# Folding layer 1's modulation into its attention weights and taking the attention's values from the mixer's router product

## The edit

- The mixer's transposed rows leave bank 6 once, unmodulated, by one copy into h_next. Each sequence's modulation is folded into weights instead: GpSimd makes, per sequence, a combined matrix wvg of 136 columns (128 of the gated and modulated wvo, 8 of the modulated router weights).
- TensorE's router product of 8 columns becomes one of 136 columns with that matrix. Its first 128 columns are the attention's values; ScalarE copies them from bank 7 into h_all at the head of its next step (value_leaves). The last 8 columns are the logits; VectorE adds the shift's part (lgb) as it moves them.
- The values' bias does not depend on the row, and softmax weights sum to one. So it is added to x: a row per sequence is computed in steps 1 to 3, goes through DRAM (mod_rows) and is added by GpSimd (bias) once x is saved for the branch.
- The attention loses the value products, their eviction on VectorE and VectorE's two gated products per sequence. It reads the values from h_all. ScalarE folds the modulation into the query and key weights (wqk) for each sequence; the shift is in the evictions' bias (bqk).
- The product of Wv and Wo moves from the attention's first steps into mixer steps 1 and 2.
- SyncE issues the filling of the queues in DRAM one region per sequence, between the saves of x, and the load of w2 goes into h_next once the last keys are made.
- The branch (taken only if an expert keeps its rows) is adapted.

The core of the diff (semaphore names, the branch and the bookkeeping of counts are left out):

```diff
@@ -75,6 +75,10 @@
         self.wr = sb("wr", [P, NE])
+        self.wvo = sb("wvo", [P, D])
+        self.wvg = sb("wvg", [P, 2, D + NE])
+        self.lgb = sb("lgb", [P, NB, NE])
+        self.bqk = sb("bqk", [P, 2, NB])
         self.br = sb("br", [P, NE])
...
@@ -238,10 +249,21 @@
                 sp.dma_start(dst[:], a[key]).then_inc(S["aw_in"], 16)
-            for e in range(NE):
+            for b in range(NB):
+                sp.wait_ge(S[f"rows_in{b}"], 16)
+            sp.wait_ge(S["c_mod"], 7)
+            sp.dma_start(k.mod_rows[:, 0:D + NE], bias_rows).then_inc(S["r_out"], 16)
+            sp.wait_ge(S["r_out"], 32)
+            sp.dma_start(k.lgb[:], k.mod_rows[:, D:D + NE].rearrange("b (o e) -> o b e", o=1).broadcast_to([P, NB, NE])).then_inc(S["r_out"], 16)
+            sp.dma_start(k.queue[NE * REGION:, :].rearrange("(e p) r -> p e r", p=P), a["pad_rows"][:, NE:, :]).then_inc(S["pad_in"], 16)
+            for b in range(NB):
+                e = b
                 sp.dma_start(k.queue[e * REGION:(e + 1) * REGION, :].rearrange("(r p) w -> p r w", p=P),
                              a["pad_rows"][:, e, :].rearrange("p (o w) -> p o w", o=1).broadcast_to([P, REGION // P, ROW])).then_inc(S["pad_in"], 16)
-            sp.dma_start(k.queue[NE * REGION:, :].rearrange("(e p) r -> p e r", p=P), a["pad_rows"][:, NE:, :]).then_inc(S["pad_in"], 16)
+                wait(sp, "res_1", b + 1)
+                sp.dma_start(rows[:, b, RES_G, :], k.mod_rows[b:b + 1, 0:D].broadcast_to([P, D])).then_inc(S[f"rows_in{b}"], 16)
+                wait(sp, "o_x", NC * (b + 1))
+                sp.dma_start(k.x_keep[b], x[:, b * NC:(b + 1) * NC, :].rearrange("p c d -> p (c d)")).then_inc(S[f"x_kept{b}"], 16)
 
...
@@ -265,6 +287,12 @@
                     g_.tensor_tensor(hv(state_d[:]), hv(state[:]), bc3(ctot[:, (t // NC) % 2, 1, at:at + NH], NH, HD), ALU.mult).then_inc(S["s_sd"], 1)
+                if s == 3:
+                    fold(0)
+                if c == 0 and 1 <= b < NB:
+                    fold(b)
+                if c == 0 and 0 <= b - 2 < NB:
+                    bias(b - 2)
                 if b + 1 < NB and c == 3 and b >= -1:
...
@@ -316,6 +344,26 @@
 
+            def fold(b):
+                to = k.wvg[:, b % 2, :]
+                if b == 0:
+                    pool.wait_ge(S["c_mod"], 5)
+                if b >= 2:
+                    wait(pool, "o_w", seventh["out", NC * (b - 1) + 3] + 1)
+                g_.tensor_scalar(to[:, D:], gw[:], mod[:, 0, 4, b:b + 1], None, ALU.mult)
+                g_.tensor_tensor(to[:, 0:D], k.wvo[:], rows[:, b, GA1, :], ALU.mult).then_inc(S["w_fold"], 1)
+                wait(pool, "w_fold", 2 * b + 1)
+                g_.tensor_scalar(to[:, 0:D], to[:, 0:D], mod[:, 1, 1, b:b + 1], None, ALU.mult).then_inc(S["w_fold"], 1)
+
+            def bias(b):
+                pool.wait_ge(S[f"rows_in{b}"], 32)
+                pool.wait_ge(S[f"x_kept{b}"], 16)
+                wait(pool, "l2_xn", NC * (b + 1))
+                at = slice(b * NC, b * NC + NC)
+                g_.tensor_tensor(x[:, at, :], x[:, at, :], over_rows(rows[:, b, RES_G, :], NC), ALU.add).then_inc(S["x_bias"], 1)
+
+            k.bias = bias
+
             def set_up():
...
@@ -379,9 +427,16 @@
 
+            def value_leaves(s):
+                t = s - 4
+                wait(act, "o_r", seventh["out", s] + 1)
+                ac.activation(h_all[:, t // NC, (t % NC) * P:(t % NC) * P + P], bank[7][:, P:2 * P], ACT.Copy).then_inc(S["v_ev"], 1)
+
             def body(s, b, c, between=None):
...
                 front = 0 <= f < NB
+                if chunk(s - 5):
+                    value_leaves(s - 1)
                 if s == -5:
...
@@ -421,12 +476,7 @@
                         tb, at = t // NC, (t % NC) * P
-                        if t == 0:
-                            act.wait_ge(S["c_mod"], 3)
-                        ins = ac.activation(h_all[:, tb, at:at + P], bank[6][:, 3 * P:4 * P], ACT.Identity,
-                                            scale=mod[:, 0, 4, tb:tb + 1], bias=mod[:, 0, 3, tb:tb + 1])
-                        ins = ac.activation(k.h_next[:, tb, at:at + P], bank[6][:, 3 * P:4 * P], ACT.Identity,
-                                            scale=mod[:, 1, 1, tb:tb + 1], bias=mod[:, 1, 0, tb:tb + 1])
+                        ins = ac.activation(k.h_next[:, tb, at:at + P], bank[6][:, 3 * P:4 * P], ACT.Copy)
                     ins.then_inc(S["s_aev"], 1)
...
@@ -486,6 +536,12 @@
                     normed(b + 3)
+                if s == 1:
+                    wait(act, "o_w", seventh["set", s] + 1)
+                    ac.activation(wvT, bank[7][:, 0:P], ACT.Copy)
+                    ac.activation(bvT, bank[7][:, P:2 * P], ACT.Copy).then_inc(S["o_r"], 1)
+                if s == END - 1:
+                    value_leaves(s)
 
...
@@ -648,9 +704,23 @@
                         ins.then_inc(S["o_x"], 1)
+                    if s == 2:
+                        v.tensor_copy(k.wvo[:], bank[7][:, P:2 * P])
+                        v.tensor_tensor(bvo, bank[7][:, 2 * P:3 * P], k.bo[:], ALU.add).then_inc(S["c_mod"], 1)
+                        dve.wait_ge(S["c_mod"], 5)
+                    if s == 3:
+                        v.tensor_tensor(bias_rows[:, 0:D], bank[7][0:NB, P:2 * P], bvo[0:NB, :], ALU.add).then_inc(S["c_mod"], 1)
+                        v.tensor_copy(bias_rows[:, D:], bank[7][0:NB, 2 * P:2 * P + NE])
+                        v.tensor_scalar(k.bqk[:, 0, :], bank[7][:, 264:272], k.attn_b[:, 0:1], 0.125, ALU.add, ALU.mult)
+                        v.tensor_scalar(k.bqk[:, 1, :], bank[7][:, 272:280], k.attn_b[:, 1:2], None, ALU.add)
+                        dve.wait_ge(S["c_mod"], 6)
+                        v.tensor_tensor(bias_rows[:, 0:D], bias_rows[:, 0:D], rk[:, GA1, :], ALU.mult).then_inc(S["c_mod"], 1)
+                        dve.wait_ge(S["c_mod"], 7)
                     t = s - 4
                     if chunk(t):
-                        ins = v.tensor_copy(lg[:, t, :], bank[7][:, P:P + NE])
+                        if t == 0:
+                            dve.wait_ge(S["r_out"], 48)
+                        ins = v.tensor_tensor(lg[:, t, :], bank[7][:, 2 * P:2 * P + NE], k.lgb[:, t // NC, :], ALU.add)
                         ins.then_inc(S["o_r"], 1)
...
@@ -826,6 +898,7 @@
                 if front and c == 3:
+                    wait(pe, "v_ev", evicted)
                     wait(pe, "o_r", seventh["da", f])
...
@@ -861,9 +934,23 @@
                     between()
+                if s == 1:
+                    wait(pe, "o_r", seventh["set", s])
+                    pe.wait_ge(S["aw_in"], 16 * 11)
+                    t_.transpose(bank[7][:, 0:P], k.attn_w[:, 2, :], ident[:])
+                    t_.transpose(bank[7][:, P:2 * P], k.bv[:], ident[:]).then_inc(S["o_w"], 1)
                 if ("out", s) in seventh:
+                    wait(pe, "v_ev", evicted)
                     wait(pe, "o_r", seventh["out", s])
                     wait(pe, "s_aev", turned[s] + 1)
+                    if s == 2:
+                        t_.matmul(bank[7][:, P:2 * P], wvT, k.attn_w[:, 3, :], start=True, stop=True)
+                        t_.matmul(bank[7][:, 2 * P:3 * P], bvT, k.attn_w[:, 3, :], start=True, stop=True)
+                    if s == 3:
+                        t_.matmul(bank[7][0:NB, P:2 * P], mod[:, 1, 0, :], k.wvo[:], start=True, stop=True)
+                        t_.matmul(bank[7][0:NB, 2 * P:2 * P + NE], mod[:, 0, 3, :], gw[:], start=True, stop=True)
+                        for i in range(2):
+                            t_.matmul(bank[7][:, 264 + i * NB:264 + i * NB + NB], k.attn_w[:, i, :], mod[:, 1, 0, :], start=True, stop=True)
                     t = s - 2
...
@@ -871,7 +958,8 @@
                     if chunk(t):
-                        mm = t_.matmul(bank[7][:, P:P + NE], h_all[:, t // NC, (t % NC) * P:(t % NC) * P + P], gw[:], start=True, stop=True)
+                        wait(pe, "w_fold", 2 * (t // NC + 1))
+                        mm = t_.matmul(bank[7][:, P:2 * P + NE], k.h_next[:, t // NC, (t % NC) * P:(t % NC) * P + P], k.wvg[:, (t // NC) % 2, :], start=True, stop=True)
                     mm.then_inc(S["o_w"], 1)
...
@@ -1265,9 +1353,6 @@
             mixer_of["sync"](sp)
-            for b in range(NB):
-                wait(sp, "o_x", NC * (b + 1))
-                sp.dma_start(k.x_keep[b], x[:, b * NC:(b + 1) * NC, :].rearrange("p c d -> p (c d)")).then_inc(S[f"x_kept{b}"], 16)
             mixer_left(sp)
...
@@ -1280,6 +1365,7 @@
                 kept["together"](sp, "g_again")
+            filled(sp, ("k", NB - 1))
             sp.dma_start(w2, a["w2"]).then_inc(S["l_in"], 16)
...
@@ -1407,18 +1496,21 @@
                     ac.activation(pr[:, n % 3, :], bank[3 + n % 2][:], ACT.Exp, bias=nmx[:, n % 2:n % 2 + 1], accum_out=sm[:, n % 4:n % 4 + 1]).then_inc(S["sc_exp"], 1)
+                if c == 1 and seq(b + 2):
```

(96 more changed lines are left out.)

42 lines of the change are left out of this document (23 added, 19 removed).

## The computation

```python
mod = (silu(L0_c) @ L0_wmod).reshape(8, 6, 1, -1)             # sa, ca, ga, sb, cb, gb; |ga|, |gb| at least 0.25
h = layernorm(x) * (1 + ca) + sa
x = x + ga * (h + mamba2(h))                                  # the mixer
h = layernorm(x) * (1 + cb) + sb
x = x + gb * experts(h, top2(softmax(h @ gate_w.T)), kept)    # an expert counts only if its rows are at most 640

mod = (silu(L1_c) @ L1_wmod).reshape(8, 6, 1, -1)
h = layernorm(x) * (1 + ca) + sa                              # the attention, per sequence, one head
Q, K, V = h @ Wq.T + bq, h @ Wk.T + bk, h @ Wv.T + bv
x = x + ga * (softmax(Q @ K.T / 8) @ V @ Wo.T + bo)
h = layernorm(x) * (1 + cb) + sb
top_v, top_i = top_k(h @ Wr.T + br, 2)                        # 8 experts of 512 hidden units
x = x + gb * layernorm(h + sum_i softmax(top_v)_i * expert_i(h))
```

## The kernel as it stood

| | before |
|---|---|
| time, median of 3 runs | 571.14 us (570.80 to 571.38) |
| the profiled execution's own time | 570.72 us |
| its span in the profile | 568.9 us |
| PE busy | 509.0 us (89%) |
| PEld busy | 422.2 us (74%) |
| DVE busy | 439.9 us (77%) |
| ACT busy | 351.7 us (62%) |
| POOL busy | 282.6 us (50%) |
| mean granted clock of TensorE | 0.964 |

### Its profile

The page is one execution under the profiler, slowest core; times in us unless marked ns, Lnnn a source line. Parts: engine busy times, 40 slices in busy tenths (PEclk is TensorE's granted clock), DMA queues, the critical chain, the costliest instruction groups (busy, mean ns, idle before and its releaser), DMA issues.

```text
span 568.9 us, 13640 instructions
## 1 busy us (share of the span) xinstructions
PE 509.0 (89%) x3360; PEld 422.2 (74%) x3360; DVE 439.9 (77%) x1651; ACT 351.7 (62%) x944; POOL 282.6 (50%) x349
## 2 busy tenths in 40 slices
PE   5799999999999999888999999625999999999990
PEld 3477888888888888756777777515999999999630
DVE  3848898989898989977899999972666666666275
ACT  3988787787878594545566655412656665566354
POOL 2134363535353535410166666772767666676323
PEclk9989999999999999999999999956999999999996
DMA  8399999999400000005511111112222222222293
GB/s 273 91 295 173 168 170 170 163 173 170 107 21 2 19 20 2 18 20 192 154 44 39 40 39 40 49 52 53 67 70 71 67 74 68 63 78 63 86 276 111
DMA packets 76394, 54.77 MB, mean 96 GB/s; under 512 B 10524, under 2 KB 69408, under 8 KB 76184
## 3 DMA queue, kind: packets, MB, share of 16 engines
q1 hardware_dynamic: 70352, 43.39, 39.0%
q0 software_dynamic: 4320, 8.99, 4.7%
q10 hardware_dynamic: 1640, 1.45, 0.8%
HBM read 40.62 MB, written 31.58 MB: 127 GB/s over the span
## 4 chain that ended last, share of the span: by engine, by line
PE 64%; DVE 16%; issue 7%; ACT 6%; DMA 4%; POOL 2%; ACTq 1%; SPq 0%; DVEq 0%; POOLq 0%
PE bank L1917 12%; PE bank L1935 11%; PE bank L732 5%; PE bank L734 4%; PE bank L733 4%; PE bank L850 4%; DVE nmx L1544 2%; PE bank L779 2%; PE bank L871 2%; PE bank L790 2%; PE bank L857 2%; PE bank L842 2%; POOL queue L1327 2%; DMA arena<-in_conv_w 2%; PE bank L772 2%
## 5 line engine op out<-in xcount | busy, mean ns | idle before, releaser
L1369 POOL DMA_INDIRECT results<-arena x71 | 75.8, 1068 | 54.7 <-ACT arena L1465 49.8
L1917 PE MATMUL bank<-front,arena 128*128 128x128 f32 x568 | 78.3, 282 | 1.3 <-ACT front L1459 0.3
L1327 POOL DMA_INDIRECT queue<-arena,pos x64 | 63.1, 985 | 28.6 <-issue 13.8
L1935 PE MATMUL bank<-h_all,front 128*128 x568 | 75.2, 276 | 0.1
L297 POOL TENSOR_TENSOR arena<-arena,half_neg 128x1 f32<-128x1 f32 x32 | 19.7, 615 | 109.4 <-ACT arena L486 109.4
L1917 PEld LDWEIGHTS bank<-front,arena 128*128 128x128 f32 x568 | 70.6, 196 | 4.6 <-issue 3.2
L1935 PEld LDWEIGHTS bank<-h_all,front 128*128 128x128 f32 x568 | 69.1, 192 | 0.3 <-issue 0.3
L1694 DVE COPY arena<-arena 128x516 f32 x71 | 36.2, 510 | 42.4 <-PE bank L1917 35.2
L1459 ACT ACTIVATE front<-bank 128x128 f32<-128x128 f32 x71 | 19.7, 277 | 54.2 <-PE bank L1908 54.2
L1707 DVE TENSOR_SCALAR front<-bank,arena 128x128 f32<-128x128 f32 x142 | 42.8, 343 | 5.3 <-PE bank L1917 5.0
L732 PE MATMUL bank<-h_hi,wc_hi 128*128 128x512 f32 x96 | 44.9, 468 | 1.1 <-ACT arena L465 1.1
(11 more groups left out here) (297 smaller groups left out, 1390.0 us busy)
## 6 DMA issues: line engine op xcount, KB each, us to landing
queue<-in_pad_rows SPq DMA_DIRECT2D x8, 2178.0 KB, 35.8
arena<-queue SPq DMA_DIRECT2D x71, 66.0 KB, 1.8
rows<-mod_rows SPq DMA_DIRECT2D x8, 384.0 KB, 6.0
x_keep<-x SPq DMA_DIRECT2D x8, 256.0 KB, 2.0
arena<-in_w SPq DMA_DIRECT2D x1, 2048.0 KB, 8.9
h_all<-in_w SPq DMA_DIRECT2D x1, 2048.0 KB, 8.0
h_all<-results SPq DMA_DIRECT2D x8, 256.0 KB, 5.1
arena<-results SPq DMA_DIRECT2D x8, 256.0 KB, 5.0
```

Source lines behind the costliest of these rows:

```text
L1327: pool.indirect_dma_start(k.queue, bass.IndirectOffsetOnAxis(ap=pos[:, s, i, c0 + j:c0 + j + 1], axis=0), row[:, s * NC + c0 + j, i, :], N ...
L1369: pool.indirect_dma_start(k.results, bass.IndirectOffsetOnAxis(ap=xg[:, c, D:D + 1].bitcast(I32), axis=0), yw[:, c, :], None).then_inc(S[f ...
L1917: mm = t_.matmul(bank[(2 if g < NG // 2 else 6) + p][:, g * P:g * P + P], wc[:, p, g * P:g * P + P], xt[:, p, :], start=True, stop=True)
L1935: mm = t_.matmul(bank[4 + p][:, 0:D], ht[:, p, g * P:g * P + P], w2[:, e, g, :], start=(g == 0), stop=(g == NG - 1))
```

## Forecast, written ahead of the run

Work moved into the mixer was to cost its TensorE time alone (busy 49.58 of 50 us); the attention needs TensorE and VectorE. Terms: -7.7 + 3.1 + 1 + 0.5 = -3.1 us on 571.1, so 568.0 us, between 563.0 and 573.0.

## On the chip

New time over old: 1.0095, so slower.

The changed kernel takes 576.89 us (median of 10 runs, 574.81 to 580.90) against 571.69 us for the kernel before in the same runs (10 runs, 570.80 to 573.50). The ratio is 1.0095, 95% interval 1.0067 to 1.0122: slower by 5.2 us. Over all its 25 runs beside the changed kernel and its variants the kernel before took 571.95 us, and the gains and losses against it in the experiments are counted from that; the ratios are taken over the runs and are up to 0.0014 away from the quotients of the medians.

What follows compares the result with a forecast made beforehand.

Steps and rivals of the forecast that it cites:

- GpSimd's new work: Mixer: GpSimd takes the folds and a bias pass into its idle time; not counted in the sum.
- ScalarE's exchange of two evictions for two copies: Mixer: ScalarE exchanges two evictions for two cheaper copies; not counted in the sum.
- The attention's gain: Attention: removed value products, eviction and gated weights give 1.1 us a sequence for seven sequences, -7.7 us.
- The set-up: Mixer steps 1 to 3: set-up products move there and grow by four small ones, about +1 us.
- The wider product: Mixer: the router's product grows from 8 to 136 columns, 0.10 us for each of 32 chunks, +3.1 us.
- The wait for the last value copy: Ahead of the attention: the new wait for the last value eviction may cost 0.5 us.
- The experts: After the attention: the scatters and the experts follow unchanged, with no term in the sum.
- its strongest counter-case: Mixer: TensorE waits or VectorE slows, 0.3 us a chunk, +9.6 us, ending near 577; slower had chance 0.20.
- Its other half: Mixer: TensorE waits for the ScalarE copy that empties the shared bank; 0.3 us a chunk, +9.6 us.

## Afterwards

### Why the prediction was wrong

The prediction was 568.0 us, faster by 3.1; measured was 576.9, slower by 5.2. Two terms of its sum were sized well, two were mis-sized, and two costs were missing from it; the missing ones made the change slower. The times inside the kernel that follow compare single profiled executions, by the starts of VectorE's scan in each mixer chunk and of its write of x in each attention chunk; they are good to some tenths of a microsecond.

**GpSimd's new work was not counted, because GpSimd was half idle. This is the step that failed, and the main cause.** The prediction held that work moved into the mixer is paid by its TensorE time alone, and that GpSimd takes the folds and the bias pass into its idle time. But GpSimd's passes follow one another in the order of its program. The folds and the bias pass, 2.7 us in one step out of four, were put at the head of that step, ahead of a power that VectorE needs for the next normalization and TensorE needs behind it. In the mixer's steady part the late result costs little: the kernel before with such passes added loses 0.2 us up to the 29th chunk, and moving them behind the power gains 0.9 us in 25 chunks at most. At the 29th chunk's step, where the next sequence's convolution no longer fills TensorE, it is costly: VectorE waits 1.66 us, TensorE 1.77 us, and its granted clock, 1.00 until then, falls right behind that wait to the low of its two levels (1.2 GHz). With the same passes moved behind the power, in the same step, the kernel took 572.9 us, 4.0 less than the changed one. The kernel before with nothing but such passes at the same places took 575.4 us, 3.5 more than without; in its profile 3.3 us of that lie between the 29th chunk's scan and the attention's first write of x. The second of these also shows that neither TensorE's wider product nor ScalarE's copies are needed for a loss of this kind.

**A ScalarE fold ahead of a product was overlooked.** The prediction named only ScalarE's exchange of two evictions for two copies, and put it at nothing. But ScalarE also folds the modulation into the query and key weights, one step ahead of the query's product, and for the first sequence both fell into one mixer step: TensorE waited 2.1 us, and its product then took 1.94 us instead of 1.10. With the folds of the first two sequences made at the attention's first step the kernel took 573.7 us, 3.2 less than the changed one. Both edits together gave 570.6 us, 6.3 less, nearly the sum of their single gains (7.2), and the change then is a gain of 1.4 us over the 571.95 us that the kernel before took in all its runs (ratio 0.9973, 0.9955 to 0.9991).

**The clock is part of the loss, by how much is open.** Between 228 and 284 us the changed kernel's TensorE spent 13.7 us at the low level and the kernel before none. With GpSimd's passes moved it was 10.2 us, with the query and key weights folded early 13.6, with both 6.9, and in the kernel before with the passes added 6.8. So the early weights alone won their 3.2 us without any less time at the low level. The Trainium skill, TensorE: Matmul & The Clock Gate, section Part 1: The HAM clock gate, says that the array's clock is halved when the engine has been idle. By that rule a wait can be paid twice, once as idle time and once in the products behind it, and the trace agrees: the query's product over 512 columns took 1.10 us before and 1.94 us behind the wait. The rule speaks of idle time, and here TensorE was not idle throughout ahead of the fall, so that the measurement decides: it was busy for 2.23 of the 4 us from 234 to 238 us, and the clock fell at 238. No run took the clock's share of the 5.2 us by itself.

**The attention's gain was put at 7.7 us and was 5.1.** The prediction took 1.1 us for each of seven sequences, between the 1.26 us of VectorE's removed work and TensorE's. From the sixth to the twenty-second of the attention's 32 chunks the changed kernel gains 0.8 to 1.0 us a sequence (its writes of x are late by 12.9, 12.0, 11.2, 10.3 and 9.3 us at every fourth), which is what the four value products took of TensorE in the chain of the kernel before (0.89 us). The step from one chunk to the next that shrank is the one where the products stood: 5.3 to 4.4 us. So what was won has the size of TensorE's removed time and not of VectorE's, though the chain of waits there named VectorE's lines; this is read from the traces, and no run removed the one without the other. The gain behind the twenty-fifth chunk is 0.5 us only, and about 1 us is given back between the third and the fifth chunk, in the changed kernel and in all its variants; there the changed kernel's chain runs over ScalarE's fold of the next query weights (0.40 us).

**The set-up was put at 1 us and took 2.1.** The changed kernel and its three variants all lose 2.1 us between the scans of the mixer's third and fourth chunk; the kernel before with GpSimd's passes alone loses nothing there. Ahead of the fourth scan VectorE has two new passes (0.28 us each) and TensorE two new products (0.44 us together), and two old passes of VectorE took 1.50 and 0.57 us instead of 0.69 and 0.16 while GpSimd worked beside them. That these parts make up the 2.1 us is read from the traces; no run took them apart.

**The wider product was sized well.** Put at 0.10 us each, it took 0.40 us instead of 0.29. In the kernel with both edits the mixer's scans fall back by 1.9 us over 25 chunks, less than 0.08 us each, so even this was not paid in full.

**The wait for the last value copy was put at 0.5 us and is about that.** ScalarE's last copy of values ends at 271.96 us, and TensorE's next product, which waits for it, starts at 272.16 after 0.72 us of idle time; the product in its place waited 0.30 us in the kernel before.

**The experts were said to follow unchanged, and gained.** The changed kernel and its three variants each gain 1.5 us between the first and the last expert tile, the kernel before with GpSimd's passes alone nothing. From the attention's last write of x to the end the gain is 2.5 us in the changed kernel and 0.3 in the one with both edits, whose low clock at the experts' start lasted 3.4 us longer. No run shows why.

The prediction named this ending as its strongest counter-case, VectorE slowed beside the added GpSimd passes, with 577 us (its own terms add up to 577.6), and gave slower 0.20. The time was met and the engine was named, but not the mechanism: the price was spread as 0.3 us over each of 32 chunks, while the late results cost a few steps of the overlap, together with the query weights' wait and the low clock. Its other half, TensorE waiting for the ScalarE copy that empties the shared bank, is not seen from 60 to 228 us. Behind that TensorE's weight loads wait for such a copy twice in the changed kernel (1.8 and 1.1 us), but TensorE waited ahead of the same products in the kernel before too (1.82 us at 259.1 us), so that no net cost can be read off.

What stays open: with both edits there are still 2.3 us more than before between the 29th chunk's scan and the attention's first write of x (2.9 more behind the mixer's last scan), with 6.9 us at the low clock. Why the experts run 1.5 us shorter, and how much of the spread between executions of one kernel (574.8 to 580.9 us for the changed one) comes with the clock, was not looked into. Nor was the filling of the queues in DRAM, which SyncE now spreads over the mixer, varied by itself; from the 29th chunk's scan to the first write of x the DMA share is 0.49 in the changed kernel and 0.05 in the one before.

### What to carry to other kernels

Idle time of an engine is not free room: read what the engine's next result is and who waits for it, and put new work behind that result and not ahead of it; here that order was worth 4.0 us. Look at the steps where a stage fills or drains, because the slack that hides a late result in the steady part can be gone there (here 0.2 us of loss over 28 chunks and 3.3 us in the overlap behind them, for the same passes), and TensorE can lose its clock as well. Where one engine's lines fill the chain of waits and another is 98% busy in the same window, size a saving by the second one's removed time too, and don't count on more than the smaller of the two; here 0.9 us a sequence was won of 1.26 us of VectorE's work.

### What the hardware showed that was not expected

VectorE's passes on tiny tiles became several times longer when GpSimd worked beside them. Groups from 60 to 220 us: the kernel before, the changed kernel, and the kernel before with GpSimd's passes alone.

```profile
L562 DVE SCALAR_TENSOR_TENSOR arena<-arena 128x16 f32<-128x16 f32 x6 | 1.1, 176 | 0.2
...
L558 DVE TENSOR_TENSOR arena<-arena 128x16 f32<-128x16 f32 x6 | 1.1, 175 | 0.2
```

```profile
L618 DVE SCALAR_TENSOR_TENSOR arena<-arena 128x16 f32<-128x16 f32 x6 | 4.1, 682 | 0.2
...
L614 DVE TENSOR_TENSOR arena<-arena 128x16 f32<-128x16 f32 x6 | 2.5, 410 | 0.2
```

```profile
L571 DVE TENSOR_TENSOR arena<-arena 128x16 f32<-128x16 f32 x6 | 4.4, 738 | 0.2
...
L575 DVE SCALAR_TENSOR_TENSOR arena<-arena 128x16 f32<-128x16 f32 x6 | 1.8, 302 | 0.2
```

The two passes over 128x16 elements took 0.176 and 0.175 us in the mean, in the changed kernel 0.68 and 0.41, and with GpSimd's passes alone 0.30 and 0.74. The means mix two kinds. Where GpSimd's pass over 512 columns had begun just ahead, the small pass lasted until that one ended; elsewhere it mostly kept its 0.18 us. The changed kernel at 123 us:

```profile
122.88 0.17 DVE L614 TENSOR_TENSOR arena<-arena 128x16 f32<-128x16 f32 x1
122.96 1.27 POOL L363 TENSOR_TENSOR x<-x,rows 128x512 f32<-128x512 f32 x1
...
123.09 1.18 DVE L618 SCALAR_TENSOR_TENSOR arena<-arena 128x16 f32<-128x16 f32 x1
```

L614 began ahead of GpSimd's pass and kept its time; L618 began 0.13 us behind the start of GpSimd's and ended at 124.27 us, 0.04 us after GpSimd's. The Trainium skill, SBUF — State Buffer, section Who interferes with whom, says that a VectorE instruction with two SBUF inputs contends with a GpSimd instruction that reads SBUF. These passes have two SBUF inputs, and the trace agrees. A pass over 128x4 elements with one input was held up in the same way, though: at 105.72 us it took 1.23 us beside a GpSimd pass that had begun at 105.64, and its mean from 60 to 220 us went from 0.148 to 0.936 us. VectorE's larger passes out of PSUM in the same window kept their times (the scan 1.21 us in both kernels).
